# Preparation of a graph transformer kernel in another order, and ScalarE's q,k,v copy one round later

**Trace summary.** The page is one execution under the profiler, slowest core; times in us unless marked ns, Lnnn a source line. Parts: engine busy times, 40 slices in busy tenths (PEclk is TensorE's granted clock), DMA queues, the critical chain, the costliest instruction groups (busy, mean ns, idle before and its releaser), DMA issues.

```text
span 3790.5 us, 61072 instructions
## 1 busy us (share of the span) xinstructions
PE 2448.8 (65%) x14327; PEld 1737.6 (46%) x14418; DVE 2720.1 (72%) x6715; ACT 1751.7 (46%) x4008; POOL 2552.9 (67%) x2599
## 2 busy tenths in 40 slices
PE   2777777366666666665477777646666666666543
PEld 1333333255555555555233333235555555555443
DVE  5666666577777777777578787767777777777666
ACT  1666666333343343343376666623433333343355
POOL 3666665677777777776555555577777777777657
PEclk8888888577677776666688888857677777767565
DMA  7999998544444444544599999744444444444250
GB/s 192 361 369 398 413 404 344 150 135 137 136 136 136 138 136 138 134 134 123 175 402 361 398 399 377 299 135 139 134 135 138 134 135 138 134 132 133 75 145 32
DMA packets 315310, 783.06 MB, mean 207 GB/s; under 512 B 77836, under 2 KB 242476, under 8 KB 302464
## 3 DMA queue, kind: packets, MB, share of 16 engines
q0 software_dynamic: 110192, 650.31, 47.9%
q1 hardware_dynamic: 196067, 128.13, 12.8%
q10 hardware_dynamic: 8704, 0.54, 0.2%
HBM read 335.58 MB, written 573.46 MB: 240 GB/s over the span
## 4 chain that ended last, share of the span: by engine, by line
POOL 46%; issue 19%; PE 16%; DMA 6%; ACT 6%; DVE 5%; SPq 1%; POOLq 0%; DVEq 0%; another core or an unknown queue 0%; ACTq 0%
POOL region L776 42%; PE bank L1099 10%; DMA relation_table<-region,scatter_node 5%; ACT region L864 4%; PE bank L1120 3%; POOL aggregated_rows L786 2%; PE bank L1129 2%; ACT arena L882 1%; DVE region L1530 1%; DMA region<-relation_table,key_of 1%; POOL rstd L748 1%; DVE bn_in L1513 1%; DVE arena L1558 1%; PE bank L1144 1%; SPq L480 1%
## 5 line engine op out<-in xcount | busy, mean ns | idle before, releaser
L776 POOL DMA_INDIRECT region<-relation_table,key_of x1664 | 1635.7, 983 | 519.1 <-issue 504.8
L1259 PE MATMUL bank<-region,arena 128*128 128x136 f32 x3328 | 733.8, 386 | 427.3 <-DVE region L1718 339.2
L1259 PEld LDWEIGHTS bank<-region,arena 128*128 128x128 f32 x3328 | 624.8, 272 | 519.8 <-DVE sums L1733 279.4
L1099 PE MATMUL bank<-sums,arena 128*128 128x512 bf16 x1958 | 644.8, 434 | 299.2 <-ACT region L864 268.6
L1530 DVE COPY region<-bank 128x512 f32<-128x512 f32 x896 | 589.8, 687 | 294.7 <-PE bank L1099 231.4
L997 ACT ACTIVATE arena<-iota_free,minus_dst 128x128 f32<-128x128 f32 x1664 | 528.5, 388 | 549.5 <-PE bank L1259 544.0
L864 ACT COPY region<-bank 128x512 f32<-128x512 f32 x1152 | 617.1, 608 | 123.6 <-PE bank L1099 96.1
L1245 PE MATMUL bank<-region_q,arena 128*128 x4992 | 585.1, 277 | 87.3 <-DVE arena L1704 79.9
L1696 DVE TENSOR_TENSOR region<-bank,region 128x512 f32<-128x512 f32 x416 | 287.5, 691 | 471.0 <-DMA region<-relation_table,key_of 454.7
L1245 PEld LDWEIGHTS bank<-region_q,arena 128*128 128x128 bf16 x4992 | 504.3, 127 | 162.4 <-issue 103.7
L1733 DVE TENSOR_TENSOR sums<-sums,bank 128x136 f32 x1664 | 476.2, 286 | 75.1 <-DVE sums L1733 45.5
(11 more groups left out here) (241 smaller groups left out, 2718.1 us busy)
## 6 DMA issues: line engine op xcount, KB each, us to landing
arena<-edge_places SPq DMA_DIRECT2D x416, 128.0 KB, 3.2
region<-relation_table,key_of POOLq DMA_INDIRECT x1664
arena<-segment_flags SPq DMA_DIRECT2D x104, 128.0 KB
sums<-q_rows SPq DMA_DIRECT2D x6, 768.0 KB, 7.3
aggregated_rows<-sums SPq DMA_DIRECT2D x1, 4352.0 KB, 15.5
region<-aggregated_rows SPq DMA_DIRECT2D x16, 272.0 KB, 3.2
sums<-relation_weight_parts SPq DMA_DIRECT2D x32, 128.0 KB, 7.1
x_sorted<-arena SPq DMA_DIRECT2D x16, 256.0 KB, 12.9
```

Of the source, the lines that this page charges most:

```text
L776: pool.indirect_dma_start(out=rows[:, block_.r, q * QUAD + s], out_offset=None, in_=table, in_offset=bass.IndirectOffsetOnAxis(ap=key_of[: ...
L1099: nc.tensor.matmul(bank[TABLE_BANK + k % TABLE_BANKS][:, :], x_spreadT[:, k, :], w_rel[:, k, :], start=True, stop=True).then_inc(table_psu ...
L1259: ins = nc.tensor.matmul(bank[SUM_BANK[q % 2][pair]][:, s * SUMC:(s + 1) * SUMC], onehots[:, at, 2 * pair + s], rows[:, block_.r, slot, RH ...
```

**Timings so far.**

- median of 3 runs: 3790.12 us (3786.36 to 3794.18)
- the profiled execution: time, span: 3792.92 us, 3790.5 us
- mean granted TensorE clock: 0.746 of full speed
- busy: PE, DVE, ScalarE, GpSimd: 65%, 72%, 46%, 67%
- first table store, last table store of layer 0: 107.0 us, 670.6 us
- first table store, last table store of layer 1: 1868.8 us, 2450.2 us
- chain that ended last: GpSimd, issue, PE, DMA: 46%, 19%, 16%, 6%

**Task.**

```python
def gt_layer(x, ntype, etype, src, dst, Wk, Wq, Wv, Wa, Watt, Wmsg, pri, skip, g, b):
    k = typed_linear(x, ntype, Wk).reshape(n, H, HS)     # H = 8 heads of HS = 16
    q = typed_linear(x, ntype, Wq).reshape(n, H, HS)
    v = typed_linear(x, ntype, Wv).reshape(n, H, HS)
    kT = jnp.einsum('nhd,htdo->nhto', k, Watt)           # a row per node and relation
    vT = jnp.einsum('nhd,htdo->nhto', v, Wmsg)
    a = jnp.einsum('ehd,ehd->eh', kT[src, :, etype], q[dst]) * pri[:, etype].T / SQRT_D
    att = edge_softmax(a, dst, n)
    msg = (vT[src, :, etype] * att[:, :, None]).reshape(-1, H * HS)
    hag = jax.ops.segment_sum(msg, dst, num_segments=n)
    h = jax.nn.silu(typed_linear(hag, ntype, Wa))
    alpha = jax.nn.sigmoid(skip[ntype])[:, None]
    h = h * alpha + x * (1.0 - alpha)
    return layernorm(h) * g + b
h = x
for l in range(2):
    h = gt_layer(h, ...)
out = layernorm(x + h @ ff_w + ff_b)
```

**Modification.** DVE works out the nodes' places before the edges' keys and slots; it scales layer 0's relations before it takes up the node numbers, and makes the two subtractions of their split (GpSimd made them), with the tiles' types between them. SyncE loads `pri` and q's weights, then stores the edge rows, then loads k's and v's weights (before: all the weights, then the edge rows; `pri` was in ScalarE's queue). The flags and places of the slots move to the third stage buffer; tiles 0 and 1 no longer wait for them to be stored, tile 2 does. In the fused stage ScalarE copies q, k, v of a tile out of PSUM one round later, after the round's fourth eviction instead of the sixth of the round before.

```diff
+PREP_GATES = (0, 2)
...
-        s_place = pa[:, 11700:11700 + SCOLS * P // 2]...
-        s_flag = pa[:, 13050:13050 + 2 * SCOLS * P]...
+        s_flag = pb[:, 512:512 + 2 * SCOLS * P]...
+        s_place = pb[:, 2304:2304 + SCOLS * P // 2]...
 # sync
-            load_weights(0)
+            for h in range(H):
+                sp.dma_start(rel_pri[h * HS:(h + 1) * HS, 0, :], pri[0, h:h + 1, :].to_broadcast([HS, RT])).then_inc(rel_in, 16)
+            load_qkv(0, 0)
 
             sp.wait_ge(flat_ready, 1)
             for k, field in enumerate((key_f, dst_f[:, 2:ECOLS + 2], changes[:, 0], changes[:, 1])):
                 sp.dma_start(edge_rows[:, k * P:(k + 1) * P]..., field...).then_inc(rows_built, 16)
+            load_qkv(0, 1)
+            load_qkv(0, 2)
 # gpsimd
-            left_of(0, 0)
-            left_of(0, 1)
             pool.wait_ge(nodes_ready, 1)
 # scalar
-            for h in range(H):
-                act.dma_start(rel_pri[h * HS:(h + 1) * HS, 0, :], ...).then_inc(rel_in, 16)
...
-                    if l == 0 and tile.n == 0:
-                        act.wait_ge(prep_done, 1)
+                    if l == 0 and tile.n in PREP_GATES:
+                        act.wait_ge(prep_done, PREP_GATES.index(tile.n) + 1)
...
                     if tile.real:
                         evict(tile, ACT_HEADS[2:4])
+                    if tile.shift(2).real:
+                        keep_qkv(tile.shift(2))
...
                         evict(tile, ACT_HEADS[4:6])
-                    if tile.shift(3).real:
-                        keep_qkv(tile.shift(3))
 # tensor, fused stage
-                    pe.wait_ge(nodes_ready, 1)
+                    pe.wait_ge(types_known, 1)
 # vector: the keys and slots (up to slot_rows_ready) now behind the places (up to place_row)
-            link(v.tensor_tensor(type_cmp, ...))        # and three more: the tiles' types
+            scale_relations(0)
             dve.wait_ge(nodes_psum, 1)
...
             dve.sem_inc(nodes_ready, 1)
-            scale_relations(0)
+            def left_of_first(n):
+                dve.wait_ge(rel_cast, n + 1)
+                v.tensor_tensor(rel_f[0], rel_f[0], rel_p[0][n], ALU.subtract).then_inc(rel_left, 1)
+            left_of_first(0)
+            link(v.tensor_tensor(type_cmp, ...))        # and three more: the tiles' types
+            dve.sem_inc(types_known, 1)
+            left_of_first(1)
             dve.wait_ge(slot_rows_in, 16 * SCOLS)
...
             dve.wait_ge(slot_copied, SCOLS)
-            dve.wait_ge(flags_stored, 32)
-            dve.wait_ge(places_stored, 16)
-            dve.wait_ge(pad_rows_stored, 16)
             dve.wait_ge(slot_kept, SCOLS)
             v.memset(junk2[:, :], 0.0).then_inc(prep_done, 1)
 # vector, fused stage, at the head of a round
+                    if l == 0 and tile.n == PREP_GATES[1]:
+                        dve.wait_ge(flags_stored, 32)
+                        dve.wait_ge(places_stored, 16)
+                        dve.wait_ge(pad_rows_stored, 16)
+                        v.memset(junk2[:, :], 0.0).then_inc(prep_done, 1)
```

More of the change, by code:

```diff
@@ L245, in gnn_kernel @@
         slot_kept = sem("slot_kept")
-        prep_done, nodes_ready = sem("prep_done"), sem("nodes_ready")
+        prep_done, nodes_ready, types_known = sem("prep_done"), sem("nodes_ready"), sem("types_known")
         layer_const_in, alpha_exp, layer_const_ready = sem("layer_const_in"), sem("alpha_exp"), sem("layer_const_ready")
@@ L300, in gnn_kernel @@
         s_valid = pa[:, 10800:10800 + SCOLS * P].rearrange("p (c e) -> p c e", c=SCOLS)
-        s_place = pa[:, 11700:11700 + SCOLS * P // 2].bitcast(BF16).rearrange("p (c e) -> p c e", c=SCOLS)
         s_a = pa[:, 12150:12150 + SCOLS * P].rearrange("p (c e) -> p c e", c=SCOLS)
-        s_flag = pa[:, 13050:13050 + 2 * SCOLS * P].rearrange("p (k c e) -> p k c e", k=2, c=SCOLS)
         bound_row = pa[:, 14850:14850 + NTILES - 1]
@@ L316, in gnn_kernel @@
         pb = region_b
+        s_flag = pb[:, 512:512 + 2 * SCOLS * P].rearrange("p (k c e) -> p k c e", k=2, c=SCOLS)
+        s_place = pb[:, 2304:2304 + SCOLS * P // 2].bitcast(BF16).rearrange("p (c e) -> p c e", c=SCOLS)
         upper = pb[:, 0:P]
@@ L467, in _, with load_qkv @@
         def _(sp):
+            def load_qkv(ph, k):
+                for half in (slice(0, NT // 2), slice(NT // 2, NT)):
+                    sp.dma_start(w_qkv[:, half, k * D:(k + 1) * D], (Wq, Wk, Wv)[k][ph, half].rearrange("t d o -> d t o")).then_inc(weights_in, 16)
             def load_weights(ph):
@@ L477, in load_weights @@
                 if ph < 2:
-                    for k, w in enumerate((Wq, Wk, Wv)):
-                        for half in (slice(0, NT // 2), slice(NT // 2, NT)):
-                            sp.dma_start(w_qkv[:, half, k * D:(k + 1) * D], w[ph, half].rearrange("t d o -> d t o")).then_inc(weights_in, 16)
+                    for k in range(3):
+                        load_qkv(ph, k)
                 else:
@@ L816, in _ @@
                                   w[0, h].rearrange("t d o -> d t o")).then_inc(rel_in, 16)
-            for h in range(H):
-                act.dma_start(rel_pri[h * HS:(h + 1) * HS, 0, :], pri[0, h:h + 1, :].to_broadcast([HS, RT])).then_inc(rel_in, 16)
             act.wait_ge(hot_hi_ready, 1)
@@ L1393, in _ @@
             chain.step(v.tensor_tensor(changes[:, 1], dst_here, dst_f[:, 3:ECOLS + 3], ALU.not_equal))
[L1394 to L1409, removed]
             dve.wait_ge(placed_psum, 1)
@@ L1436, in _ @@
             v.tensor_copy(place_row[:, :], pos)
+            dve.wait_ge(key_in, 16 * 4)
+            link(v.scalar_tensor_tensor(key_f, src_i, float(RT), typ_i, ALU.mult, ALU.add))
+            v.memset(junk2[:, :], 0.0).then_inc(flat_ready, 1)
+            dve.wait_ge(bound_psum, 1)
+            link(v.scalar_tensor_tensor(starts, bank[2][:, 0:NTILES - 1], 1.0, iota_free[:, 0:NTILES - 1], ALU.add, ALU.add))
+            for l in range(L):
+                v.tensor_scalar(done[0:1, l:l + 1], starts[0:1, FIRST_LATE - 1:FIRST_LATE], float(l * 4 * NQUADS), None, ALU.add)
+            link(v.tensor_copy(slot_no, slot_i))
+            v.tensor_copy(slots_done[:, :], done[0:1, 0:L])
+            link(v.tensor_tensor(slot_cmp, bc(slot_no, 2, NTILES - 1), bc(starts, 1, SCOLS), ALU.is_ge))
+            link(v.tensor_reduce(slot_dt, slot_cmp, AX.X, ALU.add))
+            link(v.tensor_tensor(slot_et, slot_no, slot_dt, ALU.subtract))
+            link(v.tensor_scalar(slot_et, slot_et, float(EROWS - 1), None, ALU.min))
+            v.tensor_scalar(slot_base, slot_dt, float(P), None, ALU.mult)
+            v.tensor_copy(slot_et_i, slot_et).then_inc(slot_rows_ready, 1)
             tiles_free = bc(iota_free[:, 0:SORTED_TILES], 1, NTILES)
@@ L1462, in _ @@
             dve.sem_inc(nodes_ready, 1)
-            scale_relations(0)
+            def left_of_first(n):
+                dve.wait_ge(rel_cast, n + 1)
+                v.tensor_tensor(rel_f[0], rel_f[0], rel_p[0][n], ALU.subtract).then_inc(rel_left, 1)
+            left_of_first(0)
+            link(v.tensor_tensor(type_cmp, bc(iota_free[:, 0:SORTED_TILES], 2, NT), bc(first_tile, 1, SORTED_TILES), ALU.is_ge))
+            link(v.tensor_reduce(type_f, type_cmp, AX.X, ALU.add))
+            link(v.tensor_scalar(type_of_tile[:, :], type_f, -1.0, None, ALU.add))
+            link(v.tensor_copy(tile_type[:, :], type_of_tile[0:1, :]))
+            dve.sem_inc(types_known, 1)
+            left_of_first(1)
             dve.wait_ge(slot_rows_in, 16 * SCOLS)
```

**Forecast.** The prediction took the preparation up to 92.46 us and the two table stages, with DMA engines 92% busy, as what matters. Savings of 12 + 8 + 15 = 35 us from 3790 gave 3755 us, range 3734 to 3780.

**After the run.** Faster: a run takes 1.4% less time than it did.

The changed kernel takes 3739.39 us (median of 4 runs, 3737.34 to 3741.63) against 3791.99 us for the kernel before in the same runs: a ratio of 0.9864, 95% interval 0.9847 to 0.9881, or 52.6 us less. The forecast was 3755 us (3734 to 3780).

What follows compares the result with a forecast made beforehand.

Steps and rivals of the forecast that it cites:

- The mechanism: Layer 1's fused stage: at the copy's later place PE's turning is done before ScalarE comes; 60 waits, 111.8 us in all.
- the sum 12 + 8 + 15: Preparation 12 us, layer 0's table stage 8 and layer 1's 15: together 35 us less.
- 8 us for layer 0: Layer 0's table stage: 8 us less, its second half being DMA-limited already.
- 15 for layer 1: Layer 1's table stage: 15 us less, as ScalarE's copy no longer waits for PE's turning.
- the pace that the transfers allow: Both table stages: at 405 GB/s a tile needs about 8.4 us, against 8.95 and 9.24 before.
- that discount: Both table stages: only 8 and 15 us counted, with the DMA engines busy 92% of both stretches at 369 GB/s.
- the remark on layer 0's second half: Layer 0's table stage: its second half is DMA-limited already, so 8 us was counted for that layer.
- The preparation: 12 us forecast: Start up to 92.46 us: 15.6 us on the path, counted as 12 for DVE's subtractions and the second q,k,v copy behind the slots.
- storing the edge rows earlier: Preparation, SyncE's queue: edge rows go behind q's weights alone instead of q, k and v's, about 5 us.
- two subtractions that leave GpSimd: Preparation: subtractions and their casts leave the place between GpSimd's gathers, 56.8 to 62.9 us, about 6 us.
- the first tiles need not wait for flags and places to be stored: Preparation's end: first two tiles start without that landing; last slot copy near 87.9, gate at 92.46, 4.6 us.
- The named way to a slower end: Table stages: PE's projection waits 1 us longer per round, GpSimd stores later; 128 tiles at 0.2 us net, 3804 us; slower 0.06.

**Why the prediction was right, and which of its terms were too small.**

The changed kernel takes 3739.39 us, 52.6 us less than before; forecast were 3755 us, 35 us less. The mechanism was right: the copy's wait for PE's turning (its transposes of the next tile) went away and the table stages became faster until the transfers held them. Of the sum 12 + 8 + 15, for the preparation and the table stages of layers 0 and 1, the last two terms were too small: 10.4, 18.4 and 26.8 us were measured.

**The main cause: the place of ScalarE's q,k,v copy.** With the copy's move alone, and the old preparation, the kernel took 3753.92 us against 3790.12 us, and the table stages ran at 8.67 and 8.82 us per tile against 8.95 and 9.23 before; with the new preparation alone it took 3783.5 us, with layer 1 at 9.26 us per tile. The ring of waits can be read in one round of layer 0 before, in the timeline of its start (L1099 the table's matmuls, L1120 the turning, L879 and L882 the copy, L864 ScalarE's evictions, L711 the table's store):

```profile
109.87 1.24 PE L1099 MATMUL bank<-sums,arena 128*128 128x512 bf16 x4
...
110.95 0.61 PE L1120 MATMUL bank<-identb,sums 128*128 128x128 bf16 x8
...
111.67 0.80 ACT L879 CAST sums<-bank 128x768 bf16<-128x768 f32 x1 [1.82 <-PE bank L1120]
...
112.37 0.48 ACT L882 COPY arena<-bank 128x384 f32<-128x384 f32 x1
...
112.74 3.63 ACT L864 COPY region<-bank 128x512 f32<-128x512 f32 x7
113.46 0.13 PEld L1099 LDWEIGHTS bank<-sums,arena 128*128 128x128 bf16 x2 [2.07 <-issue]
113.49 2.48 PE L1099 MATMUL bank<-sums,arena 128*128 128x512 bf16 x8 [1.93 <-ACT region L864]
...
115.09 0.99 POOL L711 DMA_INDIRECT relation_table<-region,scatter_node  x1 [1.72 <-ACT region L864]
```

The round's last matmuls have run, but ScalarE does not evict them: its copy comes first in program order, and waits 1.82 us for the turning that PE runs last in the round. Then copy and evictions run while PE stands still 1.93 us, because its next matmuls need those banks. Each engine waits once per round for the other, and the round takes 8.0 us (stores at 107.04 and 115.09 us). The same stretch of a round after (L1104, L1125, L884 and L887, L869 and L718 are the same instructions):

```profile
103.69 0.81 ACT L884 CAST sums<-bank 128x768 bf16<-128x768 f32 x1
...
104.38 0.50 ACT L887 COPY arena<-bank 128x384 f32<-128x384 f32 x1
104.38 0.99 POOL L718 DMA_INDIRECT relation_table<-region,scatter_node  x1 [0.30 <-issue]
...
106.73 0.61 PE L1125 MATMUL bank<-identb,sums 128*128 128x128 bf16 x8
...
107.36 1.02 PE L1104 MATMUL bank<-sums,arena 128*128 128x512 bf16 x4
...
110.50 1.07 ACT L869 COPY region<-bank 128x512 f32<-128x512 f32 x2 [2.65 <-DMA relation_table<-region,scatter_node]
...
110.98 0.99 POOL L718 DMA_INDIRECT relation_table<-region,scatter_node  x1 [0.30 <-issue]
```

The copy starts with no wait for PE, PE goes from the turning into the next round's matmuls without one, and the next stores are 6.6 us apart (104.38 and 110.98). Already at 110.5 us ScalarE has waited 2.65 us for a store instead. In layer 1 ScalarE's waits for the turning, 111.8 us before, are gone, and its and DVE's waits for the stores rise from 11.6 to 154.9 us: the transfers have become the limit.

**The terms that were too small: 8 us for layer 0, "whose second half is DMA-limited already", and 15 for layer 1.** They measured 18.4 and 26.8 us. The forecast put the pace that the transfers allow at about 8.4 us a tile, from the 405 GB/s of this stretch of the kernel before (us, engines' busy times, granted clock, DMA share, GB/s):

```profile
300.00:640.00 340.00, 248.44 (x1291) 121.37 (x1316) 222.68 (x340) 224.66 (x423) 208.69 (x222) 0.87 0.97 405
```

Against 8.95 and 9.23 us this leaves about 35 and 53 us open over 64 tiles. The forecast counted 8 and 15 of them, because the DMA engines were already busy 92% of the time; no row gave the size of that discount. With the table's stores cut to half their bytes, the kernel before still took 540.9 of 563.6 us in layer 0 and 573.7 of 581.4 us in layer 1: nearly all of its pace was the engines' order. The changed kernel, cut alike, fell from 545.2 to 412.9 and from 554.6 to 468.0 us. The halves of the stages, from the times at which GpSimd issues the stores, show where the discount was wrong and where it held:

| stretch, us | before | after | before, half the bytes |
|---|---|---|---|
| layer 0, store 1 to 33 | 289.3 | 274.2 | 282.2 |
| layer 0, store 33 to 64 | 274.2 | 271.0 | 258.6 |
| layer 1, store 1 to 33 | 299.9 | 275.8 | 299.0 |
| layer 1, store 33 to 64 | 281.5 | 278.8 | 274.7 |

The first halves brought 15.1 and 24.1 us, the second halves 3.2 and 2.7. So the remark on layer 0's second half was right. Wrong was to discount the first halves too: in layer 1's, half the bytes changed next to nothing (299.9 and 299.0 us), though the DMA engines were 92% busy over the stage. The waits for the stores' buffers told this better than the busy share: in the kernel before 8.9 us on DVE and 2.7 on ScalarE in the whole of layer 1's stage (41.4 and 15.0 in layer 0's). The pace of the transfers itself was put a little low: 8.65 and 8.80 us came, at 388 to 413 GB/s.

The Trainium skill, DMA: Bandwidth & Descriptors, section Where 436 GB/s comes from, puts the ceiling of the ports between the DMA engines and SBUF at about 435 GB/s and the HBM side at about 358 GB/s per core, half of a stack's 716, and says that the HBM side binds transfers between HBM and SBUF. The trace of the changed kernel, with one core at work, does not bear out the last: it moved 413 GB/s over 325 us of layer 0, at a DMA share of 0.99, above 358 and 5% under 435.

**The preparation: 12 us forecast.** The forecast added up about 5 us for storing the edge rows earlier, 6 for two subtractions that leave GpSimd, and 4.6 because the first tiles need not wait for flags and places to be stored. Of these 15.6 us it took off 3.6 for more work on DVE. The first table store came 10.4 us earlier; with the preparation alone 8.2 us by that store and 6.6 us by the median. The parts were read rightly (edge rows 5.2 us earlier, the first gather of x 14.1 us), but two things not in the sum held the start: the relation weights, which released the first table matmul only at 79.47 us, and the first group's input rows, whose store stood behind flags and places and kept PE waiting 6.73 us for the second tile's split. So the term came out near, but in part by luck: what was lost is not what the forecast took off. The wait for that store was in the trace of the kernel before, where GpSimd stood 12.56 us until 93.71 us for it, 1 us behind the point at which the first table tile might start. Stored ahead of those, the rows landed sooner and the first table store came at 93.1 instead of 96.6 us; the time did not show it.

**The named way to a slower end** was that PE's projection waits for the later copy, 1 us more per round than is saved. It does wait, 12.5 us in 28 rounds of layer 0 and 17.3 us in 33 of layer 1, about 0.5 us each, and GpSimd's split waits for the copy 150.0 us in 63 rounds of layer 1. In stages that now wait for transfers this costs nothing that can be seen: the pace with half the bytes, 6.55 us, is well under the 8.65 that the transfers allow.

**The copy's order within its old round already brings much.** With the copy left in its old round but behind the last eviction, layer 0 ran at the new pace (8.64 us per tile) and layer 1 at 9.04; the kernel took 3752.86 us. Layer 1's first half was as fast as in the changed kernel (273.4 and 275.8 us); its second half had one stop in which ScalarE waited 18.6 us for residual rows. Whether the copy's place causes that stop stays open.

**What to carry to other kernels.**

In an engine's program, an instruction that waits for another engine's last step of a round should not stand ahead of work which that engine needs to begin the next round; here a copy of 1.3 us at such a place cost 0.3 to 0.4 us per tile, and would have cost about 2 us per tile but for the transfers behind it (8.59 against 6.55 us with half the bytes, 9.11 against 7.43 in the second layer). Before a busy DMA is taken for the limit, look for who waits for the buffers that it empties. Here hardly anyone did in layer 1 (11.6 us of 581.4), the engines' order was the limit, and the gain reached down to the transfers' own pace, which is not the same in all of a stage. When several early steps are moved up, follow each queue to the next consumer, since here the next load and store in line took back 4 to 7 us of a head start of 14 to 17.

**What the runs showed that was not expected.**

TensorE's granted clock rose with the new order. With half stores, from 110 to 500 us, its mean was 0.89 of full speed in the old order, a mix of the two levels, and 1.00 (2.4 GHz throughout) in the new one, where PE was busy 341 instead of 294 of 390 us. With full stores it rose from 0.86 to 0.90 at the start of layer 0's stage and from 0.85 to 0.92 in layer 1's. What the clock alone is worth there was not tried.

With the first group's input rows stored ahead of flags and places, their store was issued at 69.53 us and released its waiter only at 81.26 us, 11.7 us later; in its usual place it was issued at 77.77 us and released the waiter at 84.73. So its landing moved by 3.5 us where its issue moved by 8.2. The loads of the relation weights stand right ahead of it in the queue; whether they held it up was not tried.

The stretch between the two table stages took 1197.9 to 1208.2 us in the profiled executions of the kernels with full stores, though no edit changes its program beyond its ends: 10 us of scatter, so that a gain of 3 us in another stage can be read from a trace and not from a handful of times.
